# Expert weights copied by VectorE in place of ScalarE, and table values loaded without bounds checks

### What is the reference?

```python
def _linear_attention(x, W_qkv, W_out):        # H=16 heads of D=8, chunks of 32, causal
    qkv = x @ W_qkv.T
    q = (jax.nn.elu(q) + 1.0) * scale
    k = jax.nn.elu(k) + 1.0
    ...
        num = jnp.einsum('bhlm,bhme->bhle', attn, vi) + jnp.einsum('bhld,bhde->bhle', qi, S)
        den = attn.sum(-1) + jnp.einsum('bhld,bhd->bhl', qi, Z)
    ...
    out = num / den[..., None]
    return out @ W_out.T

def _swiglu(h):
    glu = jnp.minimum(h[..., ::2], LIMIT)
    lin = jnp.clip(h[..., 1::2], -LIMIT, LIMIT)
    return glu * jax.nn.sigmoid(ALPHA * glu) * (lin + 1.0)

def _L0_ffn_ref(x, norm_scale, gate_w, gate_b, w1, b1, w2, b2):   # 32 experts, top 4, F=128
    t = _rmsnorm(x, norm_scale)
    g = t @ gate_w.T + gate_b
    ...
    vals, idx = jax.lax.top_k(gf, K)
    w = jax.nn.softmax(vals, axis=-1)
    combine = jnp.zeros((T, E), dtype=tf.dtype).at[jnp.arange(T)[:, None], idx].add(w)
    h1 = jnp.einsum('th,efh->tef', tf, w1) + b1
    h = _swiglu(h1)
    hw = h * combine[:, :, None]
    out = jnp.einsum('tef,ehf->th', hw, w2) + combine @ b2
    return x + out.reshape(B, S, H)

xn = _layernorm(x)                              # x: 16 sequences x 512 x 128, float32
x = x + attention(xn) + ffn(xn)
```

### What does the change do?

ACT no longer copies the weights of a tile into wslot; DVE does it with a `tensor_copy`, after `up` and `hidden` of a tile (and after the step of `places`, where there is one), and DVE loads the four columns of a body from the table. All loads of table values into registers, on every engine, leave out the comparison with their bounds. The order of the copies and what they wait for (y_done of three tiles before) are the same, and the last body is taken out of the loop.

```diff
--- before.py
+++ after.py
@@ -234,7 +234,9 @@
 
         def table(entries, engine, largest):
 
-            return nc.values_load_multi_w_load_instructions(entries, engines=[engine], min_val=0, max_val=largest)[1]
+            return nc.values_load_multi_w_load_instructions(
+                entries, engines=[engine], min_val=0, max_val=largest,
+                skip_runtime_bounds_check_because="the tables are built from counts that are clamped on the chip")[1]
 
         def pad(e, engine, g, first, n, done):
 
@@ -487,24 +489,11 @@
             act.wait_ge(c_loaded, 48)
             w1 = W[:].rearrange("p (n c) -> p n c", n=NE)[:, :, 0:2 * FF]
             act.activation(w1, w1, ACT.Copy, scale=prm[:, P_NS:P_NS + 1]).then_inc(w1_ready, 1)
-            act.wait_ge(w1_ready, 1)
-            act.wait_ge(bias_ready, 1)
-            act.wait_ge(tabs_ready, GROUPS)
-
-            def weights_in(n, q, col):
-
-                act.wait_ge(y_done, since(n, UNROLL - 1))
-                act.activation(wslot[q][:], W[:, ds(col, WROW)], ACT.Copy).then_inc(w_ready, 1)
-
             def rows_in(n, q):
 
                 act.wait_ge(ft_done, n + (UNROLL + 1))
                 act.wait_ge(l_done, since(n, UNROLL - 1))
                 act.activation(xT[q][:], XTB[q % 2][:, 0:FT], ACT.Copy).then_inc(xT_ready, 1)
-
-            def places_of(n, count):
-
-                return table(wtab[0:1, ds(n, count)], mybir.EngineType.Activation, (NE - 1) * WROW)
 
             def swish(n, q):
 
@@ -517,35 +506,26 @@
                 act.wait_ge(y_stored[q], stored)
                 act.activation(yo[q][:], YB[q % 2][:, 0:FT], ACT.Copy, scale=1.0 / ALPHA).then_inc(y_ready, 1)
 
-            for n, col in enumerate(places_of(0, AHEAD)):
-                weights_in(n, n, col)
             for n in range(AHEAD):
                 rows_in(n, n)
-            at = places_of(AHEAD, UNROLL)
             for q in range(UNROLL):
                 rows_in(q + AHEAD, (q + AHEAD) % UNROLL)
                 swish(q, q)
                 if q >= 2:
                     rows_out(q - 2, q - 2, 16)
-                weights_in(q + AHEAD, (q + AHEAD) % UNROLL, at[q])
             LAST = TILES // UNROLL - 1
             with act.Fori(1, LAST) as i:
-                at = places_of(i * UNROLL + AHEAD, UNROLL)
                 for q in range(UNROLL):
                     n = i * UNROLL + q
                     rows_in(n + AHEAD, (q + AHEAD) % UNROLL)
                     swish(n, q)
                     rows_out(n - 2, (q - 2) % UNROLL, i * 16 + 16 * (q >= 2))
-                    weights_in(n + AHEAD, (q + AHEAD) % UNROLL, at[q])
-            at = places_of(LAST * UNROLL + AHEAD, UNROLL - AHEAD)
             for q in range(UNROLL):
                 n = LAST * UNROLL + q
                 if q < UNROLL - AHEAD:
                     rows_in(n + AHEAD, q + AHEAD)
                 swish(n, q)
                 rows_out(n - 2, (q - 2) % UNROLL, 16 * (LAST + (q >= 2)))
-                if q < UNROLL - AHEAD:
-                    weights_in(n + AHEAD, q + AHEAD, at[q])
             for q in (2, 3):
                 rows_out(LAST * UNROLL + q, q, 16 * (LAST + 1))
 
@@ -1099,21 +1079,49 @@
                     TT(gidx[:, ds(part * PART, PART)], gsum[:], er[:, 1, ds(part * PART, PART)],
                        ALU.add).then_inc(gidx_ready, 1)
 
+            def places_of(n, count):
+
+                return table(wtab[0:1, ds(n, count)], mybir.EngineType.DVE, (NE - 1) * WROW)
+
+            def weights_in(n, q, col):
+
+                dve.wait_ge(y_done, since(n, UNROLL - 1))
+                dve.tensor_copy(wslot[q][:], W[:, ds(col, WROW)]).then_inc(w_ready, 1)
+
+            LAST = TILES // UNROLL - 1
+            dve.wait_ge(w1_ready, 1)
+            dve.wait_ge(bias_ready, 1)
+            dve.wait_ge(tabs_ready, GROUPS)
+            at = places_of(0, AHEAD + UNROLL)
+            for q in range(AHEAD):
+                weights_in(q, q, at[q])
             up(0, 0)
+            weights_in(AHEAD, AHEAD, at[AHEAD])
             for q in range(1, UNROLL):
                 up(q, q)
                 hidden(q - 1, q - 1)
+                weights_in(q + AHEAD, (q + AHEAD) % UNROLL, at[q + AHEAD])
             dve.wait_ge(rank_step, SEQS * 2)
             for g in range(GROUPS):
                 with dve.Fori(g * GROUP_PARTS + 1, (g + 1) * GROUP_PARTS + 1) as i:
+                    at = places_of(i * UNROLL + AHEAD, UNROLL)
                     for q in range(UNROLL):
                         up(i * UNROLL + q, q)
                         places(g, i - 1, q)
                         hidden(i * UNROLL + (q - 1), (q - 1) % UNROLL)
-            with dve.Fori(GROUPS * GROUP_PARTS + 1, TILES // UNROLL) as i:
+                        weights_in(i * UNROLL + (q + AHEAD), (q + AHEAD) % UNROLL, at[q])
+            with dve.Fori(GROUPS * GROUP_PARTS + 1, LAST) as i:
+                at = places_of(i * UNROLL + AHEAD, UNROLL)
                 for q in range(UNROLL):
                     up(i * UNROLL + q, q)
                     hidden(i * UNROLL + (q - 1), (q - 1) % UNROLL)
+                    weights_in(i * UNROLL + (q + AHEAD), (q + AHEAD) % UNROLL, at[q])
+            at = places_of(LAST * UNROLL + AHEAD, UNROLL - AHEAD)
+            for q in range(UNROLL):
+                up(LAST * UNROLL + q, q)
+                hidden(LAST * UNROLL + (q - 1), (q - 1) % UNROLL)
+                if q < UNROLL - AHEAD:
+                    weights_in(LAST * UNROLL + (q + AHEAD), q + AHEAD, at[q])
             hidden(TILES - 1, UNROLL - 1)
```

### What did one profiled run look like?

One profiled execution on the slowest core, in us unless ns is written; L12 is line 12 of the kernel. 1 busy time (PEld: TensorE's weight loads), 2 busy tenths in 40 slices (PEclk: granted clock), 3 DMA queues, 4 the chain that ended last, 5 costly groups with the idle time before them and its releaser, 6 DMA issues.

```text
span 945.8 us, 20854 instructions
## 1 busy us (share of the span) xinstructions
PE 714.1 (76%) x4422; PEld 602.7 (64%) x4422; DVE 720.6 (76%) x1906; ACT 499.7 (53%) x1388; POOL 561.4 (59%) x564
## 2 busy tenths in 40 slices
PE   1336451019999998599998988999999898898884
PEld 1224341007887887487888876877777777777763
DVE  5789996008888888388777766899999889889883
ACT  2668675007777777377777772344433333333322
POOL 0277777777777777276000027438878777777751
PEclk9999999999999999799999998999999999999986
DMA  8612355225666666467445452112322222222211
GB/s 258 271 70 101 129 176 197 94 81 176 202 186 204 201 189 197 154 185 203 145 148 157 139 173 64 40 37 67 83 67 69 72 70 72 69 72 69 62 40 33
DMA packets 97919, 118.78 MB, mean 126 GB/s; under 512 B 16736, under 2 KB 82656, under 8 KB 97760
## 3 DMA queue, kind: packets, MB, share of 16 engines
q1 hardware_dynamic: 80736, 82.78, 28.0%
q0 software_dynamic: 17152, 35.69, 12.8%
HBM read 58.37 MB, written 60.03 MB: 125 GB/s over the span
## 4 chain that ended last, share of the span: by engine, by line
POOL 51%; PE 23%; issue 20%; DVE 2%; ACT 1%; DMA 1%; POOLq 1%; DVEq 0%; SPq 0%
POOL expert_rows L389 26%; POOL W L417 10%; POOL xr L417 10%; PE kvb L680 5%; PE ob L690 5%; PE bank L683 5%; PE bank L673 2%; POOL W L402 2%; POOL xr L402 2%; PE bank L752 1%; PE bank L755 1%; PE ob L777 1%; POOL expert_rows L242 1%; PE kvb L725 1%; DMA xres<-x 1%
## 5 line engine op out<-in xcount | busy, mean ns | idle before, releaser
L389 POOL DMA_INDIRECT expert_rows<-xr,sidx x256 | 255.1, 996 | 119.1 <-issue 81.0
L417 POOL DMA_INDIRECT W<-expert_out,gidx x128 | 127.9, 999 | 154.0 <-ACT wslot L497 116.2
L1070 DVE TENSOR_SCALAR glu<-kvb,wslot 128x256 f32<-128x256 f32 x192 | 92.6, 483 | 133.9 <-PE kvb L680 133.8
L417 POOL DMA_INDIRECT xr<-expert_out,gidx x128 | 128.9, 1007 | 64.4 <-issue 37.7
L503 ACT ACTIVATE xT<-bank 128x256 f32<-128x256 f32 x192 | 74.0, 385 | 136.8 <-PE bank L673 132.9
L680 PE MATMUL kvb<-xT,wslot 128*128 128x256 f32 x384 | 121.0, 397 | 26.7 <-issue 26.7
L673 PE MATMUL bank<-cst,xin 128*128 128x128 f32 x384 | 77.3, 284 | 63.9 <-DMA xin<-expert_rows 63.9
L690 PEld LDWEIGHTS ob<-wslot,hid 128*128 128x128 f32 x768 | 112.5, 192 | 16.2 <-DVE hid L1081 5.9
L690 PE MATMUL ob<-wslot,hid 128*128 128x128 f32 x768 | 118.7, 277 | 0.0
L683 PE MATMUL bank<-xT,wslot 128*128 128x256 f32 x384 | 115.6, 383 | 0.0
L1135 DVE TENSOR_TENSOR xr<-xr,vx 128x512 f32<-128x512 f32 x128 | 113.1, 894 | 0.0
(11 more groups left out here) (158 smaller groups left out, 1445.2 us busy)
## 6 DMA issues: line engine op xcount, KB each, us to landing
xin<-expert_rows SPq DMA_DIRECT2D x192, 128.0 KB
expert_out<-yo SPq DMA_DIRECT2D x192, 128.0 KB
expert_rows<-zeros SPq DMA_DIRECT2D x50, 128.0 KB, 2.0
W<-weights SPq DMA_DIRECT2D x1, 6176.0 KB, 19.1
spill<-xc SPq DMA_DIRECT2D x16, 320.0 KB
expert_rows<-xr,sidx POOLq DMA_INDIRECT x256, 2.2
xc<-spill SPq DMA_DIRECT2D x16, 256.0 KB, 2.8
out<-xr SPq DMA_DIRECT2D x16, 256.0 KB, 2.4
```

The costliest lines, as they stand in the source:

```text
L389: pool.indirect_dma_start(out=xs[g][:, :], out_offset=bass.IndirectOffsetOnAxis(ap=sidx[:, n:n + 1], axis=0), in_=xr[:, s * L + t * E:s * ...
L417: pool.indirect_dma_start(out=yg[s % GATHERED][:, c * E:(c + 1) * E], out_offset=None, in_=yd[s // GSEQ][:, :], in_offset=bass.IndirectOff ...
L1070: TS(glu[u][:], GLB[u][:, 0:FT], wslot[q][:, WROW - 2:WROW - 1], LIMIT, ALU.add, ALU.min).then_inc(glu_ready, 1)
```

### How fast was the old version?

| what | value |
|---|---|
| time, median of 3 | 951.93 us (946.01 to 955.47) |
| profiled execution, its time and span | 945.8 us |
| busy in the span: PE, DVE, ACT, POOL | 76%, 76%, 53%, 59% |
| busy from 388 to 562 us (174 us): PE, DVE, ACT, POOL | 160.1, 131.0, 130.1, 33.4 us |
| first tile of the loop (PE L673) of group 0, of group 1 | 209.6 us, 388.7 us |
| last scatter of POOL ends, first gather after the loop (POOL L417) starts | 374.7 us, 560.5 us |
| lin L1073, hid L1081 on DVE, one | 481 ns, 417 ns |
| places on DVE: L1090, L1094, L1097, L1099, one of each per body | 0.41, 0.41, 0.41, 0.15 us |
| DVE starts, one after the other without idle time: lin, gsum, hid, glu, lin | 329.82, 330.22, 330.54, 330.91, 331.34 us |
| wslot L497 on ACT, one | 526 ns |

### What happened to the run time?

New time over old: 1.0207, so slower.

The changed kernel takes 971.39 us (median of 4, 971.01 to 971.76) against 953.7 us (median of 4, 946.01 to 959.07): ratio 1.0207, 95% interval 1.0146 to 1.0269. It is slower by about 18 us. The new kernel hardly varies (0.8 us), the old one by 13 us.

What follows compares the result with a forecast made beforehand. The prediction took DVE, saturated in the expert loop, as the bound: 32 bodies of 8.0 us and 16 of 6.9 make 366 us, plus 3 us of waits, against 353 before, so +16 us: 968 us, 80% range 944 to 999.

Steps and rivals of the forecast that it cites:

- the loop's total: Expert loop: 8.0 us in 32 bodies, 6.9 in 16, 366 us in all plus 3 us, against 353 before: +16 us.
- The loop becomes DVE's: Expert loop: DVE takes ACT's load and copies atop 4.8 us of steps a body, becoming as full as the other engine.
- Cost of the load on DVE: Each expert loop body: loading four table values without checks costs DVE 0.7 us.
- Cost of the copy and of the three steps: Expert loop on DVE: copy 0.35 us a tile, 1.4 a body; glu, lin and hid 1.2 us a tile, 4.8 a body.
- The checks: Bounds checks on table loads: left out of DVE's 0.7 us load; shorter loads on POOL and SP return a microsecond at most.
- The wait between the groups absorbs a slower first half: Between the expert loop's two groups: an 11 us wait for POOL's scatters, which a slower first half fills for nothing.
- the 3 us added for waits between two full engines: Expert loop: 3 us added to its 366 us for waits between two engines now equally full.
- What the loop gains or loses reaches the end nearly in full: From expert loop to kernel end: the loop's change carries through nearly in full, except the 11 us wait between groups.

### Why was the prediction right in its time, and wrong in two of its steps?

The prediction said 968 us, the measurement 971.39 us. That closeness is luck in part: it hides two misses of opposite sign, the loop's total forecast too high and the attention stage held fixed.

- **The loop becomes DVE's: right.** DVE was said to be full in the loop bodies after the change. TensorE's second product waited for DVE's last step (hid) not at all before and 36.0 us after, and DVE's first step (glu) no longer waits for TensorE at nearly every tile.
- **Cost of the load on DVE: right in kind, its size too small.** The load of four columns was put at 0.7 us a body without checks. DVE stands 0.73 to 1.36 us at each body's start. With the same copies on DVE but constant columns, so no load (every tile is then multiplied by the same few experts' weights), the bodies that also compute the places of outputs took 6.63 instead of 7.60 us, so the load cost 0.97 us there, and 0.8 in the others. This is the main cause of the slowdown: without the load the kernel took 929.95 us, and the loop ended 26.5 us earlier than in the changed kernel.
- **Cost of the copy and of the three steps: over-estimated.** The copy was taken as 0.35 us of DVE's time for each tile; it lasts 0.355 us, but the next instruction starts 0.27 us after it began (4 x 0.08 = 0.3 us a body less). The three steps of a tile were taken as 1.2 us and start 1.13 us apart in all (472.81 less 471.68), another 0.3 us a body. From 32 to 386 columns a copy grew from 0.204 to 0.355 us, 0.43 ns a column, less than half of the slope assumed at the long end of the range. The Trainium skill, page VectorE: DVE Perf Modes, section Mode 2×_2P, says that an operation with one source, both sides in SBUF, runs at two elements a cycle even in float32. The trace agrees as far as it goes: from the same short copy to hid, which reads two tensors, the slope is 0.95 ns a column (0.204 to 0.417 us for 256), and that of the copy is 0.43.
- **The checks: counted as gone from the load, never priced where they stood before.** "A microsecond or so" was given to the shorter loads on other engines. Leaving out the checks alone, with everything still on ACT, gave 926.77 us against 953.74: ACT's gap at a body's start fell from 1.63 to about 0.85 to 1.1 us, the body from 7.0 to 6.3, and POOL's scatters ended 5 us sooner. With the checks put back in the changed kernel DVE stood 2.14 us in a body at full clock, 1.0 us more, and up to 2.65 us in others; the time was 1031.96 us, in part because TensorE's granted clock was 0.86 on average from 270 to 530 us, where it was 0.99 in the changed kernel.
- **The wait between the groups absorbs a slower first half: right.** TensorE's wait for the rows of the second group shrank from 11.3 to 2.4 us. The scatters that set it did not stay put, as was assumed: they ended at 382.8 instead of 374.7 us. The mean scatter from 215 to 365 us took 1.02 us before and 1.08 after; without checks it took 0.97 us with the copies on ACT and 1.03 us with them on DVE, and the second of these had no loads on DVE.
- **The loop's total: mis-sized, +16 us forecast, +10.6 measured** (353.5 us before, 364.2 after, from the first tile to attention). Bodies with places were put at 8.0 us and took 7.60 in the second group and 7.8 in the first; those without were put at 6.9 and took 6.89. The smaller copies and steps outweigh the larger load, and the 3 us added for waits between two full engines were not needed.
- **What the loop gains or loses reaches the end nearly in full: wrong.** This step held the attention stage fixed, and it grew from 382.7 to 395.5 us between the two traces. Of the 12.8 us, 7.6 lie in the eleven intervals of a sequence each that can be timed from one of POOL's sums of gathered outputs to the next. Once in a sequence a product of DVE and a gather of POOL start within 0.03 us of each other. Where the gather loses, it and a later one take 1.4 to 1.5 us instead of 0.95, and the sequence about 23.9 instead of 22.85 us. With a memset of 0.09 us ahead of that product, and the loop as it is in the changed kernel, the kernel took 954.46 us and its stage 378.3 us; against the kernel before on the same chip that is a ratio of 1.0062, where the changed kernel had 1.0207. So most of the stage's growth can be undone without touching the loop; that this one tie makes all of it is not shown. The Trainium skill, page SBUF — State Buffer, section Who interferes with whom, says that a DVE instruction with two inputs in SBUF contends with a GpSimd instruction that reads SBUF, and reports a probe in which such a DVE instruction did not stall a DMA. The gathers behind DVE's two-input product bear out the first, 1.48 against 0.95 us, and here the issuing of a DMA was lengthened.

So the change is a gain and two losses. By the ends of the loop in the traces: leaving out the checks moves it from 563.1 to 540.6 us, copying on DVE to 547.0, loading the columns on DVE to 573.5. Net +10.4 us. The rest, 7 us by the medians and 12.8 us between the two traced executions, is the attention stage. What stays open is why all four executions of the changed kernel take 971 us while those of the kernel before take 943 to 959, and what sets the ends of the stage: the kernel with only the checks left out had intervals of 23.9 us and more from 726.9 us on, yet a stage of 381.5 us.

### What carries over to other kernels?

Price a move of work between engines together with the scalar work that comes along. Here one load of register values in each loop body made the loop end 26.5 us later, because DVE did nothing else meanwhile; in the bodies it cost 0.8 to 0.97 us each, and a wait for the scatters between the groups hid the rest. The 192 copies moved the end of the loop by 6.4 us, and not through the fuller engine's own time: the second group took 157.5 us with the copies on DVE and 157.7 with them on ACT, but POOL's scatters ended 6.6 us later. Look first for the part of a change that helps by itself: the checks alone left out, with copies and loads where they were, gave 926.77 us. And where two engines meet in a long stage once per iteration, compare the intervals of the iterations before you put a difference of a per cent down to the code that was changed.

### What did the runs show that was not expected?

- Bounds checks of four values: about 1.0 us on DVE in a body at full clock (2.14 against 1.15 to 1.28 us of standing, bodies of 7.85 against 6.9 us), about 0.6 to 0.7 us on ACT (1.63 against 0.85 to 1.1, bodies of 7.0 against 6.3 us).
- The order of two instructions that start within a few hundredths of a microsecond of each other went with the length of each sequence of the attention stage, 22.85 or 23.9 us; with 0.09 us of work put in ahead of one of them the traced kernel was 16.8 us shorter.
- With the checks on DVE, TensorE's granted clock was 0.87 on average from 400 to 540 us, and 1.00 in that stretch in every other kernel. DVE's standing alone does not bring this about: from 545 to 640 us it stood 2.14 us in each body of 7.85 us, and the clock was 1.00.
